# A graph-network kernel: the opening of all engines in another order, its normalisations moved from VectorE to ScalarE

### What does this kernel compute?

```python
# x [32, 256, 128], adj [32, 256, 256], f32
h = relu(layernorm(x))
d = adj.sum(axis=1) ** (-0.5)
x = x + (d[:, :, None] * adj * d[:, None, :]) @ (h @ weight) + bias
x0 = relu(layernorm(x))                        # the input of the second layer
c = relu(bn1(conv1d(x0.T, conv1_w)))           # width 1
c = bn2(conv1d(c, conv2_w, pad=8))             # 17 taps, 128 -> 128 channels
x_conv = relu(c + x0.T).T
s = x0 @ w_se.T + b_se
A = exp(-squared_distances(s))                 # [256, 256] for each graph
x_nmp = A @ relu(x0 @ w_msg.T + b_msg)
gates = GRU([x_conv, x_nmp], x0)               # w_ih, w_hh
return x + gates
```

### What does the change do?

The opening's instructions are put in another order on all five queues. On GpSimd the roots of the first and second pair stand ahead of the vectors that need `cols` and `bse`; `x` of pair 0 is the first load of ScalarE's queue, and pair 1's arrays are loaded ahead of `rows` and `w0`. The three normalisations of the opening (`norm_x1` of pairs 0 to 2) move from VectorE to ScalarE, for which GpSimd makes the product of mean and root (`shift1`) right behind each root. Weight differences and their low parts on VectorE are placed one by one instead of in blocks, most of them behind the statistics. Adjacency copies, transposes, scaled copies (`relu_h0`) and the third pair's aggregation can be issued for one graph of a pair alone. Waits are added where the new order needs them.

```diff
--- before.py
+++ after.py
...
@@ -292,9 +293,11 @@
                 sp.sem_inc(y_stored[q], 16)
             for b in range(2):
                 sp.dma_start(ADJ[0][:, b], adj_pairs[0, :, b]).then_inc(adj_loaded[0][b], 16)
+            sp.dma_start(X[1][:], x_pairs[1]).then_inc(x_loaded[1], 16)
+            for b in range(2):
+                sp.dma_start(ADJ[1][:, b], adj_pairs[1, :, b]).then_inc(adj_loaded[1][b], 16)
             sp.dma_start(rows[:], rows_in.unsqueeze(0).broadcast_to([P, 2, P])).then_inc(weights_in[0], 16)
             sp.dma_start(w0[:], w0_in).then_inc(weights_in[0], 16)
-            load(1, 1)
             sp.dma_start(w_f[:, W1:W1 + P], w1_in).then_inc(weights_in[1], 16)
             sp.dma_start(wms[:], wms_in).then_inc(weights_in[1], 16)
             sp.dma_start(taps[:, 1:TAPS + 1, :].rearrange("p k o -> p (k o)"), w2_in).then_inc(weights_in[2], 16)
...
-            def aggregate(n, d, out=ps_u):
+            def aggregate(n, d, out=ps_u, graphs=(0, 1)):
 
                 pe.wait_ge(adjT_copied, TILES * (n + 1))
-                for b in range(2):
+                for b in graphs:
                     pe.wait_ge(h0_ready, 2 * n + b + 1)
                     for mt in range(NT):
                         last = pe.matmul(out[:, b * N:(b + 1) * N], h0[:, b * NT + mt, :], adjT[d][:, b, mt, :],
                                          start=mt == 0, stop=mt == NT - 1)
-                last.then_inc(u_done, 1)
+                    if b == 1:
+                        last.then_inc(u_done, 1)
...
 
 
             pe.wait_ge(ident_ready, 1)
-            keep_busy(6)
+            keep_busy(5)
             transpose_adj(0, 0)
-            keep_busy(6)
-            pe.wait_ge(adjT_copied, TILES)
-            transpose_adj(1, 1)
+            keep_busy(5)
+            pe.wait_ge(adjT_copied, 2)
+            transpose_adj(1, 1, graphs=(0,))
+            pe.wait_ge(adjT_copied, 4)
+            transpose_adj(1, 1, graphs=(1,))
             aggregate(0, 0)
             pe.wait_ge(weights_in[0], 32)
             project(0, ps_out, uT_early)
-            keep_busy(6)
             aggregate(1, 1, ps_u1)
             project(1, ps_out1, uT_early)
+            keep_busy(6)
+            pe.wait_ge(uT_ready, 2)
+            transpose_adj(2, 0, ps_adjT2, graphs=(0,))
             transpose_h(0)
-            keep_busy(6)
+            keep_busy(3)
             pe.wait_ge(x1_ready, 2)
-            transpose_adj(2, 0, ps_adjT2)
+            transpose_adj(2, 0, ps_adjT2, graphs=(1,))
             pe.wait_ge(weights_in[1], 32)
+            pe.wait_ge(adjT_copied, 2 * TILES)
+            message_inputs(0, 0)
+            pe.wait_ge(hT_lo_ready, 1)
+            transpose_h(1)
             pe.wait_ge(w1_lo_ready, 1)
             pe.wait_ge(consts_ready, 16)
             first_conv(0, 0)
-            message_inputs(0, 0)
-            transpose_h(1)
+            pe.wait_ge(hT_lo_ready, 2)
+            transpose_k(0)
+            pe.wait_ge(c1_hi_ready, 1)
             pe.wait_ge(c1_ready, 1)
             first_conv(1, 1)
+            pe.wait_ge(msg_b_ready, 1)
+            distances(0)
+            pe.wait_ge(x1_ready, 1)
+            aggregate(2, 2, graphs=(0,))
+            transpose_adj(3, 1, ps_adjT3, graphs=(0,))
+            aggregate(2, 2, graphs=(1,))
+            pe.wait_ge(kern_ready, 2)
+            message_inputs(1, 1)
+            project(2)
+            pe.wait_ge(c1_hi_ready, 2)
+            pe.wait_ge(c1_ready, 2)
...
             pe.wait_ge(adjT_copied, 3 * TILES)
             own_conv(1, 0, 20)
-            aggregate(2, 2)
+            pe.wait_ge(adjT_copied, 3 * TILES + 2)
+            messages(0)
             own_conv(1, 20, 40)
-            pe.wait_ge(hT_ready, 2)
-            transpose_k(0)
-            pe.wait_ge(c1_ready, 2)
-            transpose_adj(3, 1, ps_adjT3)
-            project(2)
-            own_conv(1, 40, OWN_CONV)
-            pe.wait_ge(msg_b_ready, 1)
-            distances(0)
-            pe.wait_ge(kern_ready, 2)
-            message_inputs(1, 1)
-            pe.wait_ge(adjT_copied, 4 * TILES)
-            messages(0)
+            pe.wait_ge(kR_ready, 2)
             transpose_h(2)
+            own_conv(1, 40, 60)
             pe.wait_ge(hT_lo_ready, 3)
             transpose_k(1)
             pe.wait_ge(msg_b_ready, 2)
             distances(1)
+            pe.wait_ge(adjT_copied, 4 * TILES)
...
         @block.scalar
         def _(act):
+            act.dma_start(X[0][:], x_pairs[0]).then_inc(x_loaded[0], 16)
             act.dma_start(cols[:], cols_in).then_inc(weights_in[3], 16)
-            act.dma_start(X[0][:], x_pairs[0]).then_inc(x_loaded[0], 16)
             act.dma_start(bse[:], bse_in.unsqueeze(0).broadcast_to([P, FEATS])).then_inc(weights_in[3], 16)
...
-            def relu_h0(n, q):
+            def relu_h0(n, q, graphs=(0, 1)):
                 act.wait_ge(scale0_ready, 2 * (n + 1))
-                for t in range(TILES):
+                for t in range(graphs[0] * NT, (graphs[-1] + 1) * NT):
...
 
             def norm_x1(n, d):
-                act.wait_ge(shift1_ready, n - 2)
+                act.wait_ge(shift1_ready, n + 1)
...
             copy_adj(0, 0)
-            relu_h0(0, 0)
-            copy_adj(1, 1)
+            relu_h0(0, 0, graphs=(0,))
+            copy_adj(1, 1, graphs=(0,))
+            relu_h0(0, 0, graphs=(1,))
+            copy_adj(1, 1, graphs=(1,))
             copy_u(0, ps_u, uT_early)
+            act.wait_ge(u_done, 1)
+            relu_h0(1, 1)
+            act.wait_ge(weights_in[2], 16)
+            act.activation(w_hi[:, SUM_T:WEND].rearrange("p (k o) -> p k o", k=AT), taps[:, 4:1 + 4 * AT:4, :],
...
+            act.wait_ge(out_done, 1)
+            copy_u(1, ps_u1, uT_early)
             act.wait_ge(weights_in[1], 32)
             act.activation(w_hi[:, W1:WHH], w_f[:, W1:WHH], ACT.Copy).then_inc(plain_hi, 1)
-            relu_h0(1, 1)
-            act.wait_ge(out_done, 1)
-            copy_u(1, ps_u1, uT_early)
+            norm_x1(0, 0)
+            copy_adj(2, 2, ps_adjT2, graphs=(0,))
             relu_h(0, 0)
-            copy_adj(2, 2, ps_adjT2)
+            act.wait_ge(hT_done, 1)
+            norm_x1(1, 1)
+            copy_adj(2, 2, ps_adjT2, graphs=(1,))
+            relu_h(1, 1)
             act.wait_ge(vectors_ready, 4)
             act.wait_ge(consts_ready, 16)
             c1_parts(0, 0, False)
+            split_own(0)
             c1_parts(0, 0, True)
-            relu_h(1, 1)
-            split_own(0)
+            act.wait_ge(u_done, 2)
+            relu_h0(2, 0, graphs=(0,))
+            copy_k(0)
+            relu_h0(2, 0, graphs=(1,))
+            c1_parts(1, 1, True)
+            act.wait_ge(out_done, 2)
+            exp_kernel(0)
+            relu_msg(0)
+            act.wait_ge(hT_done, 2)
+            copy_u(2)
             c1_parts(1, 1, False)
             split_own(1)
-            c1_parts(1, 1, True)
+            copy_adj(3, 3, ps_adjT3, graphs=(0,))
+            act.wait_ge(own_f_ready, 2)
             act.activation(w_hi[:, OWN_T:SUM].rearrange("p (f k o) -> p f k o", f=2, k=AT), own_f[:, :, 2:2 + 2 * AT:2, :],
...
-            relu_h0(2, 0)
-            copy_u(2)
-            copy_k(0)
-            copy_adj(3, 3, ps_adjT3)
-            relu_msg(0)
-            exp_kernel(0)
-            act.activation(w_hi[:, SUM_T:WEND].rearrange("p (k o) -> p k o", k=AT), taps[:, 4:1 + 4 * AT:4, :],
...
-            relu_h0(3, 1)
-            split_nmp(0, 0)
-            relu_h(2, 2)
+            copy_adj(3, 3, ps_adjT3, graphs=(1,))
             split_sums(0, 0)
+            act.wait_ge(hT_done, 2)
+            act.wait_ge(out_done, 3)
+            norm_x1(2, 2)
             act.wait_ge(sum_z_ready, 2)
             act.activation(w_hi[:, SUM:SUM_T].rearrange("p (k o) -> p k o", k=S0 + S1), sum_z[:],
...
+            relu_h(2, 2)
+            split_nmp(0, 0)
+            relu_msg(1)
+            act.wait_ge(kernel_done, 2)
             copy_k(1)
-            relu_msg(1)
+            act.wait_ge(nmp_done, 1)
             exp_kernel(1)
+            act.wait_ge(u_done, 3)
+            relu_h0(3, 1, graphs=(0,))
+            split_sums(1, 1)
+            relu_h0(3, 1, graphs=(1,))
             act.wait_ge(weights_in[4], 32)
-            act.activation(w_hi[:, WHH:W2], w_f[:, WHH:W2], ACT.Copy).then_inc(plain_hi, 1)
-            split_sums(1, 1)
+            act.activation(w_hi[:, WHH:W2], w_f[:, WHH:W2], ACT.Copy).then_inc(gates_hi, 1)
+            act.wait_ge(c1_lo_ready, 2)
 
...
-            def norm_x1(n, d):
-                dve.wait_ge(rstd1_ready, n + 1)
-                for t in range(TILES):
-                    last = dve.tensor_scalar(xn1[:, t, :], RES[d][:, t, :], mean1[:, t:t + 1], rstd1[:, t:t + 1],
-                                             ALU.add, ALU.mult)
-                last.then_inc(xn1_ready, 1)
...
-            measure_x(0, 0)
-            combine_x(0)
-            measure_x(1, 1)
-            combine_x(1)
```

(176 more changed lines are left out.)

60 lines of the change are left out of this document (18 added, 42 removed).

### What did one profiled run look like?

How to read it: one execution, slowest core, us unless ns; L and a number is a source line. 1 busy time by engine, 2 the same in 40 slices (tenths; PEclk the granted TensorE clock), 3 DMA queues, 4 the chain that set the end, 5 groups by cost and what they waited for, 6 DMA issues and landing times.

```text
span 408.1 us, 7123 instructions
## 1 busy us (share of the span) xinstructions
PE 373.5 (92%) x2376; PEld 338.9 (83%) x2376; DVE 302.9 (74%) x796; ACT 252.9 (62%) x565; POOL 167.0 (41%) x187
## 2 busy tenths in 40 slices
PE   5676934999999999999999999999999999999993
PEld 5465923999989898989899998989898989988972
DVE  4389769677978687858787697858785888566665
ACT  2537565485858767676758585776767675663242
POOL 2713654643716182534534471617253453231000
PEclk9697995999999999999999999999999999999997
DMA  6630202001203030303021020303030000000001
GB/s 196 222 94 1 77 0 79 1 2 31 74 2 104 0 105 2 104 2 100 4 73 29 22 81 0 103 0 103 0 105 0 27 0 27 1 28 0 27 0 51
DMA packets 26938, 19.15 MB, mean 47 GB/s; under 512 B 1440, under 2 KB 26656, under 8 KB 26784
## 3 DMA queue, kind: packets, MB, share of 16 engines
q1 hardware_dynamic: 26096, 18.55, 15.0%
q10 hardware_dynamic: 816, 0.27, 0.3%
HBM read 14.62 MB, written 4.19 MB: 46 GB/s over the span
## 4 chain that ended last, share of the span: by engine, by line
PE 79%; DVE 9%; POOL 5%; issue 2%; ACT 2%; DMA 2%; ACTq 0%; DVEq 0%; POOLq 0%
PE psum L442 15%; PE psum L414 13%; PE psum L333 8%; PE psum L334 8%; PE psum L335 8%; PE psum L477 7%; PE psum L356 6%; PE psum L365 3%; PE psum L389 3%; PE psum L346 3%; PE psum L467 2%; DMA bse<-in_bse 2%; PE psum L377 2%; POOL roots L1246 1%; PE psum L371 1%
## 5 line engine op out<-in xcount | busy, mean ns | idle before, releaser
L1317 POOL TENSOR_TENSOR c_lo<-c,c_hi 128x512 fp32r<-128x512 f32 x16 | 24.9, 1557 | 100.9 <-DVE k_node L948 100.9
L1060 DVE TENSOR_TENSOR nmp_lo<-psum,nmp_hi 128x512 fp32r<-128x512 f32 x16 | 11.1, 692 | 41.2 <-ACT nmp_hi L742 41.2
L1246 POOL TENSOR_TENSOR roots<-powers,minus_half 128x8 f32<-128x8 f32 x16 | 30.8, 1924 | 23.0 <-ACT adjT L661 14.0
L1325 POOL TENSOR_TENSOR sums_lo<-sums,sums_hi 128x650 fp32r<-128x650 f32 x16 | 25.4, 1586 | 34.1 <-ACT sums_hi L692 34.1
L718 ACT ACTIVATE kL<-psum 32x256 fp32r<-32x256 f32 x32 | 12.0, 376 | 42.8 <-PE psum L457 42.4
L667 ACT ACTIVATE h<-X,shift,scale 128x128 f32<-128x128 f32 x64 | 26.3, 483 | 14.8 <-POOL shift L1250 14.8
L356 PE MATMUL psum<-adjT,h 128*128 128x256 f32 x128 | 32.1, 396 | 3.3 <-ACT h L667 3.3
L333 PE MATMUL psum<-hT_hi,w_hi 128*128 128x512 f32 x64 | 29.7, 464 | 4.2 <-DVE hT_lo L915 4.2
L477 PE MATMUL psum<-kern,msg 128*128 128x256 f32 x128 | 30.9, 385 | 1.7 <-DVE kern L1051 1.7
L442 PE MATMUL psum<-sums_hi,w_hi 128*128 128x256 f32 x168 | 29.9, 296 | 0.0
L442 PE MATMUL psum<-sums_hi,w_lo 128*128 128x256 f32 x168 | 29.8, 288 | 0.0
(11 more groups left out here) (159 smaller groups left out, 1110.8 us busy)
## 6 DMA issues: line engine op xcount, KB each, us to landing
ADJ<-in_adj SPq DMA_DIRECT2D x32, 256.0 KB, 3.0
X<-in_x SPq DMA_DIRECT2D x15, 256.0 KB, 3.7
out_y<-stretch_a SPq DMA_DIRECT2D x15, 256.0 KB, 2.3
stretch_a<-in_w SPq DMA_DIRECT2D x1, 1088.0 KB, 7.4
w_f<-in_wih SPq DMA_DIRECT2D x1, 384.0 KB, 4.8
X<-in_x ACTq DMA_DIRECT2D x1, 256.0 KB, 3.6
out_y<-stretch_a SPq DMA_DIRECT2D x2, 128.0 KB, 1.8
w_f<-in_whh SPq DMA_DIRECT2D x1, 192.0 KB, 4.2
```

Source lines behind the costliest of these rows:

```text
L1246: pool.tensor_tensor(roots0[q][:], powers0[:], minus_half[:], ALU.pow).then_inc(roots0_ready, 1)
L1317: pool.tensor_tensor(c1_lo[:, :, 2 * q:2 * q + 2, 2:2 + QPH], c1[q][:, :, C1PAD:C1PAD + N].rearrange("p b (j f) -> p f b j", f=4), c1_hi[: ...
L1325: pool.tensor_tensor(sums_lo[:, :, 2 * q:2 * q + 2, 1:SROW], sums[:, :, :, 0:SROW - 1], sums_hi[:, :, 2 * q:2 * q + 2, 1:SROW].bitcast(F32 ...
```

### What were the times without the change?

| | before |
|---|---|
| median of 3 runs | 410.57 us (409.25 to 411.88) |
| the profiled execution | 409.95 us, span 408.1 us |
| TensorE matmul busy | 373.5 us (92%) |
| VectorE busy | 302.9 us (74%) |
| ScalarE busy | 252.9 us (62%) |
| GpSimd busy | 167.0 us (41%) |

### Did it help?

Faster: a run takes 3.2% less time than it did.

| | before | after |
|---|---|---|
| median of 4 runs | 411.13 us (409.25 to 411.88) | 396.9 us (396.69 to 398.08) |
| the profiled execution | 409.95 us, span 408.1 us | 396.83 us, span 395.0 us |

The ratio is 0.9677, with a 95% interval of 0.9641 to 0.9714: 3.2% faster, 13.3 us by this ratio and 14.2 us by the medians. The forecast was 399.5 us.

The account below looks back on a forecast made before the run. A chain between queues bounds the opening; 3.9, about 5 and 5 to 8 us make some 14 to 17, less about a third leaves 11: 410.6 - 11 = about 399.5 us, between 393 and 407.

Parts of the forecast that it names:

- The bound: Opening ahead of the steady loop: a chain hopping between queues sets its span; gains there reach the end about one to one.
- First term: GpSimd's opening: the first root goes ahead of vectors waiting for cols and bse; about 3.9 us off.
- Second term: VectorE ahead of the third pair: statistics before most weight building, three normalisations moved to ScalarE; about 5 us less.
- two weight pieces on the chain: VectorE's weight building ahead of the third pair's statistics: pieces of 1.28 and 1.40 us said to be on the chain.
- Third term: TensorE's 7.41 us wait before the second pair's transposes: operands built ahead of the third pair's split win back 5 to 8 us.
- The third taken off the sum of 14 to 17 us: Whole opening: discount because VectorE becomes nearly full and new last waits can appear, leaving 11 us.
- The other worry: Opening: GpSimd's low-part splits and ScalarE's copies, now fewer beats apart, can become the new last wait; no separate size.
- The way to slower: First residual and second root: taps and bias rows landing some 8 us late delay every later stage; about 414 us.

### Why was the prediction right, and where its reasons were not?

**The main cause.** The opening ends 12.5 us earlier (the second pair's messages start at 59.08 us in place of 71.61), with nearly the same work (TensorE's idle time up to there falls from 26.7 to 15.9 us), because waiting work no longer stands ahead of ready work in the engines' lists. The largest piece is the late order: with VectorE's distance operands put back behind the third pair's splits, and ScalarE's scaled copies of the fourth pair ahead of the third pair's relu, the changed kernel took 403.55 us in place of 396.9, and a wait of TensorE of 5.33 us on VectorE came back ahead of the second pair's transposes (7.41 us in the kernel before, none in the changed one). The next is TensorE's order: with 20 convolution products put back ahead of the first pair's distances and the third pair's aggregation it took 402.77 us. The normalisations on ScalarE are worth 3 to 4 us (399.92 with them back on VectorE), and the first roots ahead of the vectors from `cols` and `bse` 3.1 us (ratio 0.9924 for that edit alone on the kernel before). These four add to 18.6 us, more than the 14.2 us measured. A part of the excess may be chance: in the traces 1.5 us of the first piece and 2 us of the second stood already ahead of the place that was edited. That the pieces overlap is likely, but no run took out two of them together, and the order of the loads and the issue for one graph alone were not tried by themselves.

**The bound was right.** The forecast said that a chain between queues bounds the opening, that the loop is full behind it and that a lead reaches the end one to one. The lead at the second pair's messages is 12.5 us, at the fourth pair's projection 12.6, and in the span 13.1.

**First term, 3.9 us for GpSimd's first root, which stood behind vectors that wait for loads: right.** In the changed kernel the root moved by 3.2 us, and the edit alone gave 3.1 us and moved every later stage by some 4 us in its trace.

**Second term, 5 us ahead of the third pair, for its statistics put before weight building and the normalisations taken off VectorE: the size by luck.** The third pair's residual did win 4.5 us on the second pair's first convolution (leads of 5.7 and 1.2 us), but not by these two steps alone. The normalisations are worth 3 to 4 us, most of it behind the third pair's residual: with them back on VectorE the second pair's state transposes start at 29.17 us in place of 29.18, and the fourth pair's projection 3.5 us later. The statistics gave nothing by themselves: put early alone, the kernel took 410.6 us against 409.72, and their result lay ready for 5.7 us until ScalarE's list came to it, with TensorE's convolution products ahead of the consumer. In the changed kernel, whose ScalarE and TensorE lists have the third pair further ahead, the result is taken up 0.3 us after it is made (33.45 and 33.77 us). The step that failed was to count two weight pieces on the chain as time won when they go. The forecast never priced what opened the way: TensorE's new order. With one part of it undone the kernel took 402.77 us, and the third pair's aggregation started at 45.53 us in place of 37.24.

**Third term, 5 to 8 us of TensorE's wait of 7.41 us ahead of the second pair's transposes: right in the changed kernel, wrong alone.** With the late order undone in the changed kernel it costs 6.6 us. Put alone into the kernel before, it gave 2.2 us (ratio 0.9946): the wait shrank to 1.90 us, but weights pushed behind the mask met GpSimd's low part of the sums, which took 4.51 us (3.23 in the kernel before), and TensorE waited 1.86 us for it. The changed kernel has two of these three weight pieces done earlier.

**The third taken off the sum of 14 to 17 us, for overlaps and new waits: too much, and for a wrong reason.** VectorE was said to become nearly full. It did not: 49.36 us busy of the first 70, against 49.54 before. What filled up was ScalarE (35.15 to 46.18) and GpSimd (30.40 to 42.58), with TensorE (43.50 to 54.08), in part because the loop starts within this stretch. The undiscounted 14 us would have been nearer to the 14.2 measured than 11, but that too would have been luck, with one piece in the sum that did not pay as said and one left out of it. The other worry was partly right: ScalarE's normalisation behind GpSimd's product is the new wait of the second pair (GpSimd's root and product took 3.11 us there, and TensorE stood 3.29 us), and between the second pair's residual and its first convolution 4 us of the early lead are given back.

**The way to slower, loads of taps and bias rows landing some 8 us late, did not come.** VectorE did wait for the taps ahead of the first residual, 3.51 us, and GpSimd for the last of `rows` and `w0`, 1.34 us; the residual still started 4.3 us earlier than before (15.58 and 19.92 us).

### What carries over to other kernels?

Where several queues run fixed lists, a result that is made earlier is worth nothing until every list between it and the end takes it up earlier: price a reordering by following one result through the lists of all its consumers, and test a part by taking it out of the finished order as well as by putting it alone into the old one, since the two can differ (6.6 and 2.2 us here). Look for the instruction at the head of a list that waits while ready work of the same engine stands behind it. And look at what GpSimd does beside an instruction of VectorE before placing it: the same normalisation took 1.11 us on VectorE alone and 2.07 and 2.35 us beside a large GpSimd instruction, and 1.65 us each time on ScalarE.

### What did the runs show of the hardware?

VectorE and GpSimd held each other up in several places where both read arrays at once. In the changed kernel, while VectorE built weight differences, GpSimd's root of the second pair took 2.01 us and its product 1.10, in place of 1.02 and 0.20 for the first pair:

```profile
18.52 1.02 POOL L1279 TENSOR_TENSOR rstd<-power,minus_half 128x4 f32<-128x4 f32 x1 [1.30 <-DVE power L922]
19.61 0.20 POOL L1281 TENSOR_TENSOR shift<-mean,rstd 128x4 f32<-128x4 f32 x1
...
24.11 2.01 POOL L1279 TENSOR_TENSOR rstd<-power,minus_half 128x4 f32<-128x4 f32 x1 [3.08 <-DVE power L922]
26.19 1.10 POOL L1281 TENSOR_TENSOR shift<-mean,rstd 128x4 f32<-128x4 f32 x1
...
25.75 1.48 DVE L1108 TENSOR_TENSOR stretch_b<-stretch_a 128x1280 f32<-128x1280 f32 x1
```

The product of 4 elements a partition ends at 27.29 us, right behind VectorE's difference at 27.23. ScalarE's normalisation took 1.65 us each time. The Trainium skill, page "SBUF — State Buffer", section "Who interferes with whom", states that VectorE and GpSimd share a pair of ports by an exclusive lock, that a VectorE instruction with two inputs in SBUF contends for it with a GpSimd instruction that reads SBUF, and that ScalarE waits for neither. This trace agrees: the difference has two inputs in SBUF, and the product took 1.10 us in place of 0.20 beside it. Not every overlap cost time: in the kernel before, VectorE's third normalisation (52.48 us) took 1.11 us beside a GpSimd root (52.41) of 1.64 us, and neither was longer than elsewhere.

TensorE's granted clock fell behind its waits and made the work that followed dearer. In the kernel before it was 0.66 of full speed on average from 10 to 20 us, where TensorE had stood 2.26 and then 3.30 us, and the first aggregation of eight products took 3.75 us; the changed kernel kept 1.00 in that stretch and its second one, of the same size, took 1.97. From 30 to 40 us the changed kernel was granted 0.51, behind a wait of 3.29 us, and the kernel before 0.76: 0.51 is about the lower of the clock's two levels (1.2 and 2.4 GHz), and an aggregation of four products took 1.91 us there (37.24) and 1.06 behind it (39.79).
